# VectorE block transposes of attention results, weight centring on ScalarE and GpSimd, new orders and banks

### What does this kernel compute?

```python
h, kvh, dh = 16, 4, 16
n = layernorm(x)
q = (n @ Wq.T), k = (n @ Wk.T), v = (n @ Wv.T)      # 16 query heads, 4 key/value heads
p = softmax(q @ k.T * dh**-0.5 + causal)
x = x + layernorm((p @ v) @ Wo.T)
f = layernorm(x) @ weight.T + pooled(layernorm(x)) @ disha   # pooled: sum over 4 groups of 64 features
out = x + layernorm(f)
```

### Which lines change?

For units 4 to 7 the result of the product with V is no longer copied by ScalarE and turned twice by TensorE. VectorE turns it in blocks of 32x32 from PSUM to SBUF, writes the inverse sums over the used PSUM bank, multiplies, and turns the blocks back straight into the operand of the output projection. The rows of Wo are put in another order on the host, and units 0 to 3 write their normed result in that order, in two instructions instead of one. The row means of Wo and of the feed-forward weight are taken by ScalarE (a sum by accumulation, then a bias), with GpSimd scaling the four sums; GpSimd also adds disha to the weight. The zeroing of QS is cut by query tile, the first part is stacked in three DMAs of 256 tokens instead of six of 128, and pairs of maxima tiles of units with short rows alternate between the two row halves of TensorE. All places in the tables of orders and all banks are new.

```diff
--- before.py
+++ after.py
 PE_AT = {
...
-    "turn_o": dict(enumerate([600, 1500, 2901, 4600, 7300, 7301, 7902, 7904], 0)),
-    "turn_o_normed": dict(enumerate([700, 1900, 3101, 5001, 7901, 7901, 7904, 7905], 0)),
+    "turn_o": {0: 603, 1: 1402, 2: 2903, 3: 4702},
+    "turn_o_normed": {0: 901, 1: 1902, 2: 3103, 3: 5402},
...
 ACT_AT = {
...
-    "copy_o": dict(enumerate([301, 1101, 2601, 4300, 6100, 7000, 7900, 7902], 0)),
-    "copy_oT": dict(enumerate([700, 1900, 3101, 5000, 7901, 7901, 7904], 0)),
+    "copy_o": {0: 305, 1: 1104, 2: 2601, 3: 4301},
+    "copy_oT": {0: 901, 1: 1901, 2: 3102, 3: 5201},
+    "wo_sums": {0: -984},
+    "wo_rows": {0: -975},
+    "wf_sums": {0: -992},
+    "wf_rows": {0: -976},
...
 DVE_AT = {
...
-    "sum_wf": dict(enumerate([-996], 0)),
-    "wo_rows": dict(enumerate([-994], 0)),
-    "wf_rows": dict(enumerate([-995], 0)),
+    "turn_blocks": {4: 8501, 5: 8703, 6: 8707, 7: 8714},
+    "invert_blocks": {4: 8701, 5: 8704, 6: 8709, 7: 8715},
+    "norm_blocks": {4: 8702, 5: 8705, 6: 8710, 7: 8716},
+    "turn_back": {4: 8706, 5: 8708, 6: 8712, 7: 8717},
+    "ln2_apply": {3: 8711, 4: 8713, 5: 8718, 6: 8719, 7: 8722},
...
 POOL_AT = {
...
+    "sum_wf": {0: -992},
+    "wo_means": {0: -978},
+    "wf_means": {0: -979},
...
+PART_TILES = [(0, (0, 1)), (0, (2, 3)), (1, (0, 1)), (1, (2, 3))]
...
+        def zero_of(tile):
+            b, t = divmod(tile, NT)
+            return QS[:, b, :, P * t:P * (t + 1)]
...
+                for k in range(heads):
+                    for item in items:
+                        _, r, s, _ = MAX_ITEMS[item]
+                        last = nc.tensor.matmul(bank("max", item)[:, w * k:w * (k + 1)],
+                                                QS[TILE * r:TILE * (r + 1), b, s + k, tokens],
+                                                KS[TILE * r:TILE * (r + 1), b, (s + k) % TG, 0:w], start=True, stop=True,
+                                                skip_group_check=True)
+                        if k == heads - 1:
+                            last.then_inc(max_in_psum, 1)
...
+            def sum_rows(which, weights):
+                for c in range(NC):
+                    last = nc.scalar.activation(w_scratch[:, NC * which + c, :], weights[:, c, :], ACT.Identity, bias=zero[:],
+                                                accum_out=w_sums[:, NC * which + c:NC * which + c + 1])
+                last.then_inc(w_summed[which], 1)
+
+            def centre_rows(which, weights, centred, done):
+                act.wait_ge(w_negated[which], 1)
+                for c in range(NC):
+                    last = nc.scalar.activation(centred[:, c, :], weights[:, c, :], ACT.Identity,
+                                                bias=w_neg[:, NC * which + c:NC * which + c + 1])
+                last.then_inc(done, 1)
...
+            def turn_blocks(u):
+                n = nth(DVE_AT, "turn_blocks", u)
+                dve.wait_ge(pv_done, FIRST[u + 1] // KVH)
+                if n > 2:
+                    dve.wait_ge(blocks_normed, n - 2)
+                nc.vector.transpose(o_turned[:, n % 2].rearrange("p (b h) r -> p h b r", h=HG),
+                                    bank("pv", u)[:].rearrange("p (h b q) -> p h b q", h=HG, b=NB)
+                                    ).then_inc(blocks_turned, 1)
+
+            def invert_blocks(u):
+                n = nth(DVE_AT, "invert_blocks", u)
+                dve.wait_ge(blocks_turned, n)
+                nc.vector.reciprocal(bank("pv", u)[:, 0:H], o_turned[:, n % 2, :, DH]).then_inc(blocks_z_inverted, 1)
+
+            def norm_blocks(u):
+                n = nth(DVE_AT, "norm_blocks", u)
+                dve.wait_ge(blocks_z_inverted, n)
+                if n > 2:
+                    dve.wait_ge(blocks_turned_back, n - 2)
+                nc.vector.tensor_tensor(o_blocks[:, n % 2], o_turned[:, n % 2, :, 0:DH],
+                                        bank("pv", u)[:, 0:H].unsqueeze(2).broadcast_to([P, H, DH]),
+                                        ALU.mult).then_inc(blocks_normed, 1)
+
+            def turn_back(u):
+                n = nth(DVE_AT, "turn_back", u)
+                dve.wait_ge(blocks_normed, n)
+                if u >= KEEP:
+                    dve.wait_ge(y_in_psum, u - KEEP + 1)
+                nc.vector.transpose(oT[:, u % KEEP].rearrange("p c (b q) -> p b c q", b=NB),
+                                    o_blocks[:, n % 2].rearrange("p (b c k) d -> p b c (k d)", b=NB, c=NC)
+                                    ).then_inc(blocks_turned_back, 1)
...
+            def sum_wf():
+                pool.wait_ge(wout_loaded, 32)
+                nc.gpsimd.tensor_tensor(wfsum[:], wout_sb[:, :, D:2 * D], dish_sb[:].unsqueeze(1).broadcast_to([P, NC, D]),
+                                        ALU.add).then_inc(wfsum_pooled, 1)
+
+            def negate_row_means(which):
+                pool.wait_ge(w_summed[which], 1)
+                nc.gpsimd.tensor_scalar(w_neg[:, NC * which:NC * (which + 1)], w_sums[:, NC * which:NC * (which + 1)],
+                                        -1.0 / D, None, ALU.mult).then_inc(w_negated[which], 1)
...
+    wo = wo.T.reshape(4, 2, 2, 16, D).transpose(1, 0, 2, 3, 4).reshape(D, D)
```

More of the change, by code:

```diff
@@ L141, in sandwich_kernel @@
     MAX_ROW, MAX_STEP = len(Q_PART), TILE // 2
-    TH = H // 2
     TG = KVH // 2
     RING = 24
-    ZERO_STEPS = 4
-    ZERO_HEADS = TH // ZERO_STEPS
     KEEP = 4
-    LOAD_AT = [(b, t) for b in range(B) for t in range(NT)]
-    PART_AT = [(b, half) for b in range(B) for half in range(HALVES)]
     UNIT_AT = UNIT_ORDER
-    ROWS_OF = [LOAD_AT.index(unit) for unit in UNIT_AT]
-    PART_OF = [rows // 2 for rows in ROWS_OF]
+    ROWS_OF = [NT * b + qt for b, qt in UNIT_AT]
+    PARTS = len(PART_TILES)
+    PART_W = [P * len(tiles) for _, tiles in PART_TILES]
+    PART_OF_TILE = {NT * b + t: j for j, (b, tiles) in enumerate(PART_TILES) for t in tiles}
+    PART_OF = [PART_OF_TILE[rows] for rows in ROWS_OF]
     GROUPS = [0, 2, 1, 3]
@@ L159, in sandwich_kernel, with has, nth, at_any @@
     FIRST = [TILES.index((u, GROUPS[0], UNIT_AT[u][1])) for u in range(UNITS)] + [len(TILES)]
+    MASKED = [s for s, (u, g, kt) in enumerate(TILES) if kt == UNIT_AT[u][1]]
     HEADS_OF = [4, 2, 1, 1]
[L162 to L167, removed]
-    NEW_PARTS = [[j for j in NEED[u] if not any(j in NEED[v] for v in range(u))] for u in range(UNITS)]
[L169 to L174, removed]
+    MAX_ITEMS = [(u, r, s, HEADS_OF[UNIT_AT[u][1]]) for u in range(UNITS) for s in range(0, TH, HEADS_OF[UNIT_AT[u][1]])
+                 for r in range(2)]
+    MAX_STEPS = []
+    for n in range(0, len(MAX_ITEMS), 2):
+        MAX_STEPS += [(n, n + 1)] if MAX_ITEMS[n][3] > 1 else [(n,), (n + 1,)]
+    MAX_DONE = [sum(k for _, _, _, k in MAX_ITEMS[:n + 1]) for n in range(len(MAX_ITEMS))]
+    NEED = [sorted({PART_OF_TILE[NT * b + t] for t in range(qt + 1)}) for b, qt in UNIT_AT]
+    NEW_PARTS = [[j for j in NEED[u] if not any(j in NEED[v] for v in range(u))] for u in range(UNITS)]
+    PE_STEPS = ["max_tile", "turn_m", "turn_o", "turn_o_normed", "pv", "transpose_x", "project_kv", "project_q", "turn_v", "wf_means",
+                "out_project", "turn_x2", "ffn"]
     def at(table, step, place):
         return [i for i, p in table.get(step, {}).items() if p == place]
+    def has(table, step, i):
+        return i in table.get(step, {})
+    def nth(table, step, i):
+        return sorted(table[step]).index(i) + 1
+    def at_any(table, step):
+        return len(table.get(step, {})) > 0
     def places(table, main):
@@ L293, in sandwich_kernel @@
         const_ready = sem("const_ready")
+        first_done = sem("first_done")
+        powexp_ready = sem("powexp_ready")
+        split_zeroed = sem("split_zeroed")
+        w_summed = [sem("wo_summed"), sem("wf_summed")]
+        w_negated = [sem("wo_negated"), sem("wf_negated")]
         k_ones_ready = [sem(f"k_ones_ready{b}") for b in range(B)]
         v_ones_ready = sem("v_ones_ready")
-        q_zeroed = [sem(f"q_zeroed{b}") for b in range(B)]
-        split_zeroed = sem("split_zeroed")
+        q_zeroed = [sem(f"q_zeroed{j}") for j in range(PARTS)]
         wfsum_ready = sem("wfsum_ready")
+        wfsum_pooled = sem("wfsum_pooled")
         w_stats_done = [sem("wo_stats_done"), sem("wf_stats_done")]
@@ L428, in _ @@
             sp.dma_start(wqkv_sb[:, 0:NC * D], wqkv[:, 0:NC * D]).then_inc(wq_loaded, 16)
-            for u in range(2, UNITS):
-                load_x(sp, u)
+            for i in range(2, WOUT_BEHIND):
+                load_x(sp, i)
             sp.dma_start(wout_sb[:], wout).then_inc(wout_loaded, 16)
             sp.dma_start(dish_sb[:], dish2).then_inc(wout_loaded, 16)
+            for i in range(WOUT_BEHIND, UNITS):
+                load_x(sp, i)
             for place in places(SP_AT, 0):
@@ L453, in _, with keep_clock @@
         def _(pe):
-            def keep_clock(step, n):
```

(133 more changed lines are left out.)

708 lines of the change are left out of this document (384 added, 324 removed), and 19 rows, old and new, of tables (ACT_AT, PE_AT).

### What did one profiled run look like?

One profiled execution on the slowest core, in us unless ns is written; L12 is line 12 of the kernel. 1 busy time (PEld: TensorE's weight loads), 2 busy tenths in 40 slices (PEclk: granted clock), 3 DMA queues, 4 the chain that ended last, 5 costly groups with the idle time before them and its releaser, 6 DMA issues.

```text
span 103.3 us, 2221 instructions; the slowest of 8 cores (103.0 to 103.3 us)
## 1 busy us (share of the span) xinstructions
PE 94.5 (91%) x595; PEld 55.7 (54%) x595; DVE 77.9 (75%) x328; ACT 77.1 (75%) x186; POOL 63.2 (61%) x133
## 2 busy tenths in 40 slices
PE   4989698997999999999999899999999999999910
PEld 1338477973745735663457433644453646688800
DVE  3367999999799999999998668987982220458571
ACT  3952435262958859999899899999998999688810
POOL 7765989992678379435883217510741849268870
PEclk9999999999999999999999999999999999999995
DMA  2978466343154800200000000000000110000232
GB/s 52 296 188 253 113 190 217 100 128 79 25 202 125 294 6 3 102 6 6 0 0 0 4 9 0 3 0 6 0 10 6 57 51 0 0 0 13 69 127 102
DMA packets 8219, 7.34 MB, mean 71 GB/s; under 512 B 784, under 2 KB 7952, under 8 KB 8208
## 3 DMA queue, kind: packets, MB, share of 16 engines
q1 hardware_dynamic: 7920, 6.95, 22.2%
q10 hardware_dynamic: 288, 0.26, 0.8%
HBM read 2.10 MB, written 1.05 MB: 30 GB/s over the span
## 4 chain that ended last, share of the span: by engine, by line
PE 61%; DMA 10%; ACT 8%; SPq 6%; issue 5%; POOL 3%; DVE 2%; POOLq 1%; ACTq 0%
PE ps_bank L632 16%; PE ps_bank L616 11%; PE ps_bank L598 9%; DMA dish_sb<-dish 6%; PE ps_bank L659 6%; PE ps_bank L677 4%; ACT PT L772 4%; ACT ln_squares L791 4%; PE ps_bank L641 4%; SPq L359 3%; DMA QS<-q_split 2%; DMA KS<-k_split 2%; PE ps_bank L649 2%; POOL ln_rstd L1033 2%; PE ps_bank L551 2%
## 5 line engine op out<-in xcount | busy, mean ns | idle before, releaser
L902 DVE CUSTOM_DVE_ANT_0 masked_scores<-ps_bank,causal 128x128 bf16<-128x128 f32 (+3 forms) x128 | 54.0, 486 | 4.3 <-PE ps_bank L598 4.2
L772 ACT ACTIVATE PT<-ps_bank 128x512 f32<-128x512 f32 x80 | 42.2, 606 | 2.2 <-PE ps_bank L616 1.7
L1102 POOL TENSOR_SCALAR_AFFINE_SELECT PT<-PT 128x512 f32<-128x512 f32 x32 | 19.6, 634 | 12.7 <-ACT PT L772 12.6
L598 PE MATMUL ps_bank<-KS,QS 64*128 64x128 f32 (+3 forms) x128 | 22.3, 353 | 1.0 <-DMA KS<-k_split 0.7
L616 PE MATMUL ps_bank<-QS,KS 64*128 64x512 f32 x80 | 20.8, 434 | 0.0
L632 PE MATMUL ps_bank<-PT,V 128*32 128x512 f32 x160 | 20.3, 601 | 0.1
L598 PEld LDWEIGHTS ps_bank<-KS,QS 64*128 64x128 f32 x128 | 13.3, 185 | 8.9 <-DVE m_raw L902 3.3
L616 PEld LDWEIGHTS ps_bank<-QS,KS 64*128 64x128 f32 x80 | 10.5, 184 | 6.0 <-DVE m_raw L902 1.9
L1033 POOL TENSOR_TENSOR ln_rstd<-ln_veps,powexp 128x1 f32<-128x1 f32 (+1 forms) x20 | 11.8, 590 | 1.7 <-POOL ln_veps L1039 0.2
L902 DVE DVE_READ_ACCUMULATOR2_ANT m_raw<- 128x1 f32 x128 | 10.6, 82 | 0.0
L911 DVE RECIPROCAL rz<-ps_bank 128x16 f32<-128x16 f32 x8 | 2.0, 255 | 9.5 <-PE ps_bank L641 9.5
(11 more groups left out here) (84 smaller groups left out, 129.1 us busy)
## 6 DMA issues: line engine op xcount, KB each, us to landing
QS<-q_split SPq DMA_DIRECT2D x9, 256.0 KB, 2.6
block_out<-xhat SPq DMA_DIRECT2D x8, 128.0 KB, 1.9
x_sb<-x SPq DMA_DIRECT2D x7, 128.0 KB, 5.0
KS<-k_split SPq DMA_DIRECT2D x12, 64.0 KB, 2.1
QS<-q_split SPq DMA_DIRECT2D x6, 128.0 KB, 2.2
wout_sb<-wout SPq DMA_DIRECT2D x1, 512.0 KB, 5.9
wqkv_sb<-wqkv SPq DMA_DIRECT2D x1, 256.0 KB, 3.3
x_sb<-x ACTq DMA_DIRECT2D x1, 128.0 KB, 2.9
```

The source lines that it names most:

```text
L598: last = nc.tensor.matmul(bank("max", n)[:, w * i:w * (i + 1)], QS[row:row + TILE, b, s, P * qt:P * (qt + 1)], KS[row:row + TILE, b, s % T ...
L772: nc.scalar.activation(PT[:, s % RING, :], bank("s", s)[:], ACT.Exp).then_inc(exp_done, 1)
L902: nc.vector.tensor_tensor_reduce(out=masked_scores[:, done % 3, 0:w], in0=bank("max", n)[:, w * i:w * (i + 1)], in1=causal[:, S - w:S], sc ...
L1102: nc.gpsimd.affine_select(out=v, in_=v, compare_op=ALU.is_ge, fill=0.0, base=0, pattern=[[0, HG], [1, P]], channel_multiplier=-1).then_inc ...
```

### How fast was the old version?

| | us |
|---|---|
| median of 3 executions | 105.13 |
| lowest and highest | 104.85, 115.45 |
| span of the profiled execution (its slowest core) | 103.3 |
| TensorE matmul busy | 94.5 (91%) |
| VectorE busy | 77.9 (75%) |
| ScalarE busy | 77.1 (75%) |
| GpSimd busy | 63.2 (61%) |

### What happened to the run time?

Change in run time: +0.84%.

The changed kernel takes 105.73 us (median of 6, 105.69 to 106.76) where the kernel before takes 105.14 (median of 6 by now): a ratio of 1.0084, 95% interval 1.0049 to 1.0119. It is slower by a little, where 101.1 was forecast. In some executions, of the kernel before too, the cores of one die, or of both, run at a granted clock of 0.83 and end several us later; those cores, and the times of those executions, are left out of every comparison and count here, and what is left is called undisturbed.

The account below looks back on a forecast made before the run. The prediction took TensorE as the bound from 60 us on and summed 105.1 - 3.0 (transposes) - 0.7 (start) - 0.3 (last unit's turn) = 101.1 us, with a range of 98.6 to 104.3.

Parts of the forecast that it names:

- TensorE bounds the time from 60 us on: From 60 us on: TensorE is busy 19.98 of 20 us, then all of 10, so work taken off it counts.
- The 24 removed transposes are 4.0 us, of which 3.0 count: Units 4 to 7: 16 transposes at 157 ns and 8 at 188 leave TensorE, 4.0 us; three quarters counted, 3.0.
- The turn of the last unit gives 0.3 us more: Last unit: its shorter turn, with no round trip to TensorE, gives perhaps 0.3 us, an estimate.
- VectorE has room for the turns: Units 4 to 7: a turn takes VectorE about 1.6 us, was 0.7; 3.6 more in all fits its free time.
- The start gives 0.7 us, because the weight sum stands on the chain ahead of the low part of q: Kernel start: moving the weight sum, 0.91 us, to GpSimd gives up to 0.9 us; 0.7 counted.
- The strongest way to the other side: Units 4 to 7: block turns cost double, VectorE lags, TensorE loses 1.5 us per unit: 107.6 us; over 2% slower: 0.07.

### Why was the prediction wrong?

The main cause of the measured time is the start. The new orders of ScalarE, GpSimd and the DMA queue and the larger stacks delay the first maxima and unit 2 and let TensorE's clock fall in some cores; with four small edits that mend most of this (GpSimd's fill of KS held behind the first xhat, ScalarE's zero fills ahead of its first copy, GpSimd's low part of k earlier, two more idle products), and the block turns as they are, the kernel takes 103.87 us instead of 105.73, quicker than the 105.1 of the kernel before. The block turns do give something, about 2.0 us, but less than forecast. Even so mended, the kernel is 2.8 us above the 101.1 forecast: 1.3 us are missing from the turns and 0.7 from the start's gain, 0.4 are the larger first stacks, and the rest is not split further. The weight centring, the paired maxima tiles and the new banks were never taken out alone.

- **TensorE bounds the time from 60 us on: right where it was tried.** With the start mended, 24 transposes put back with no wait that held them took the kernel from 103.87 to 105.89 us. They stood from 84.9 us on; for 60 to 80 us there is only TensorE's busy time to go by, 19.98 of 20 us before and 19.78 on an undisturbed core after.
- **The 24 removed transposes are 4.0 us, of which 3.0 count: the term was mis-sized.** I added up busy time (157 and 188 ns each), and busy times of matmuls in a pipeline overlap. By the start of the next product the 24 displace 2.7 us. Three quarters of that, 2.0 us, came out in the end: from the last maximum to the end the kernel went from 25.3 to 23.3 us. That the share is the forecast one is luck. The reason given was waits for VectorE, and the 24 put back have none; part of them fell into TensorE's own idle time, which is 2.9 of the 10 us from 90 us on without them and 1.1 with them. The Trainium skill, "Perfetto Trace Analysis", section "Identifying the Most-Contended Engine", warns that matmul busy share is no good measure because pipelined instructions look smaller in the trace. This case agrees that busy time misleads, but here it is the other way round: six transposes show 0.82 us and displace 0.65.
- **The turn of the last unit gives 0.3 us more: not seen as a term of its own.** The 2.0 us hold all of it.
- **VectorE has room for the turns: right.** A block turn takes 1.81 us, forecast 1.6, and TensorE is full from 80 to 90 us with them.
- **The start gives 0.7 us, because the weight sum stands on the chain ahead of the low part of q: this step failed.** The sum did leave VectorE, but the low part of q started no earlier (12.1 us in the median before and after), because its input was late, and the first maxima started at 16.3 instead of 15.4 us. There was little to gain either: the third stack of q, which carries the low part, went out in the DMA queue's own rhythm, 0.70 us behind the second, in five of the eight cores before, and 0.1 to 0.5 us later than that in the other three. I had followed the one operation that left the chain and not what the new orders put beside and ahead of the others:
  - The first part is stacked whole and no longer by halves of 128 tokens. A stack of 256 KB lands 2.61 to 2.68 us behind its issue, one of 128 KB had landed in 2.16 to 2.17; that is 0.45 us of the 0.9, and it stays with the start mended (15.8 against 15.4 us). No run put the halves back. The other half is the stack's later issue, 13.54 instead of 13.10 us, behind the late projection.
  - GpSimd's fill of KS now runs while VectorE writes the first xhat, 1.33 us instead of 0.74; with the fill held back alone these were 0.73 us and the median core went from 102.8 to 102.4 us (the time rose to 107.1 us in its one undisturbed execution, as two cores then lost their clock in the wait ahead of unit 2). The Trainium skill, "SBUF — State Buffer", section "Who interferes with whom", says that VectorE's tensor_scalar can enter a two-port mode and then shares a port pair with GpSimd that one of them holds for a whole instruction. The trace agrees: the first of the two started 0.08 us behind the fill and ended at 6.95, just behind the fill's end at 6.80, 1.02 us where it takes 0.41; the second, started after the fill, took 0.39.
  - ScalarE's zero fills moved from its idle time behind the weight work, and held the stacks of q and k for unit 2, whose maxima started at 26.4 instead of 24.7 us. With the fills early again alone, the median core went to 102.2 us and the time to 105.25; a further part of that wait was, by the trace, GpSimd's low part of k, standing behind its split of the first maxima, an edit tried only together with the others. The stack of that low part had itself not been issued later than before; it took 3.9 to 4.5 us to land instead of 2.0, right behind three q stacks of 256 KB, its last packets as a 16 KB packet of instructions ended. How much of it is that packet is open.
- **Not in the sum at all: the clock.** TensorE was idle 0.85 to 1.87 us ahead of its first transposes (before: 0.28 to 1.12), and in each of six executions at least one core ended at 103.5 us or later, 13 of 48. In the profile these were the cores whose first projection took 1.7 to 2.0 us instead of 1.10, one of them at a granted clock of 0.5. With four more idle products ahead, none of 32 cores was that late, and the kernel took 105.27 us in its one undisturbed execution.
- **The strongest way to the other side** was given as VectorE falling behind with strided turns, 107.6 us. The time did end on the other side, but not by that way: the turns cost 1.81 us, near the estimate.

In numbers, forecast against measured: behind the last maximum -3.3 against -2.0; ahead of it -0.7 against +1.4 in a core that keeps its clock; the late cores 0 against about +1.1. The sum of the measured terms is +0.5, and the time moved from 105.14 to 105.73. Not all of the 1.4 is the start: 0.5 us arise between 35 us and the last maximum, stay with the start mended, and are mostly gone by the last exponential. Cut there, the terms are -1.6, +1.1 and +1.1, and with the start mended the last exponential ends at 86.1 us, as before (86.2).

### What carries over to other kernels?

When a change comes with new orders for every engine, go through the first stage engine by engine and ask of each early step what now stands ahead of it and what now runs beside it; a step that moved into or out of another engine's idle time is worth as much as the work the change removes. Price a matmul that leaves by the start of the next one, not by its busy time. On eight cores the slowest sets the time, so a gap of TensorE that costs only some cores their clock still costs the kernel: look at every core's span, not at one timeline.

### What did the runs show of the hardware?

- A GpSimd memset of 128x1024 (0.95 us), which reads nothing, stretched a VectorE tensor_scalar of 128x256 that started 0.08 us behind it from 0.41 to 1.02 us, in all eight cores.
- TensorE's clock fell behind short gaps: after 1.53 us of idleness at the start (granted 0.52 and 0.63 in the four microseconds from 9 us), and after a stretch with 0.75 us of work in 2 us (granted 0.68, then 0.50). It did not fall in other cores with gaps of the same length: one with 1.87 us kept its clock. On two cores single products took up to 767 ns instead of 379 while the clock record said 1.00, so the durations are the surer sign.
- A VectorE transpose of 128x512 from PSUM takes 713 ns, against 598 ns for ScalarE's copy of the same size that it replaced.
- A DMA stack of 128 KB landed 2.16 us behind its issue, one of 256 KB 2.61 to 2.68 us. One of 64 KB landed in 2.0 us, and in 3.9 to 4.5 us behind three of 256 KB, with its last packets starting as a 16 KB instruction packet ended.
